# The last routed mixture of a two-layer cross-attention and expert kernel: its rows, router logits and slot numbers made in other places

## The edit

The `prepare` block is gone. For the first 14 tiles GpSimd makes the reciprocal deviations and the normalised rows between its steps of the second attention; TensorE transposes the 10 routed tiles between the attention's last steps and makes their logits in fp32 there. VectorE makes the last two tiles' rows after the attention. The one block that is left makes the six other tiles' logits, then the routed tiles' choice, and the dense rounds begin. The counting of slots is done by matmuls after the second round's first product, and the numbering is done on GpSimd, ahead of the scatters. The six other tiles' choice is made on VectorE inside the second dense round, the biases of those tiles are added after the dense rounds, and the routed results are added to X after the last rest round.

```diff
 # the second attention, TensorE, last steps
+        steps(pe, step, [(h + 1, NT - 5), (NT - 5, NT - 3), (NT - 3, NT - 1)])
+        ahead.transposes(pe, s_exp)
+        step(NT - 1, (NT - 1) % 2)
+        ahead.logits(pe, 0, s_xlo)
+        step(NT, NT % 2)
+        ahead.logits(pe, 1, s_xlo)
...
 # the second attention, GpSimd
+    def gpsimd(self, pool, probs, s_aggr):
+        pool.wait_ge(s_aggr, 8)
+        d.begin_on_gpsimd(pool, 0, made, 0)
+        probs(10, 0)
+        d.end_on_gpsimd(pool, 0, made, d.BEGIN)
+        self.normalise(pool, gp, range(0, 3), xn)
+        probs(11, 1)
...
+        probs(14, 0)
+        for h in self.retired:
+            pool.sem_clear(h)
+        probs(15, 1)
+        pool.wait_ge(s_aggr, 14)
+        d.on_gpsimd(pool, 2, made, 2 * d.LINKS)
+        self.normalise(pool, gp, range(Last.RT, NT - 2), xn)
...
 # the last mixture, TensorE
+                    for i, (ts, _, h, l) in enumerate(parts):          # the six other tiles' logits
+                        pe.wait_ge(s_xl, i + 1)
+                        for t in range(ts.start, ts.stop):
+                            cs = slice((t - ts.start) * P, (t - ts.start + 1) * P)
+                            for k in range(DK):
+                                last = product(nc, ps_l[:, t - RT, :], (h[:, k, cs], l[:, k, cs]), (rh[:, k, :], rl[:, k, :]), k == 0, k == DK - 1)
+                    last.then_inc(s_lg, 1)
                     for r in range(E + 1):
-                        if r == 1:
-                            warm(nc, g, ps_h[:, 1, 0, 0:D], 18)
...
-                        if r == 0:
+                        if r == 1:
+                            pe.wait_ge(s_sh, 1)
                             pe.wait_ge(s_both, 1)
-                            nc.tensor.matmul(ps_c[:, 0], g.before[:], both[:, 0:RT, :], start=True, stop=True)
-                            nc.tensor.matmul(ps_c[:, 1], g.ones[:], both[:, 0:RT, :], start=True, stop=True).then_inc(self.s_ct, 1)
+                            nc.tensor.matmul(ps_c[:, 0:RT, :], g.before[:], c.both, start=True, stop=False)
+                            nc.tensor.matmul(ps_c[:, RT, :], g.ones[:], c.both[:, 0, :], start=False, stop=False)
+                            for t in range(RT):
+                                to = RT - t - (t == 0)
+                                last = nc.tensor.matmul(ps_c[:, t + 1:t + 1 + to, :], g.ones[:], c.both[:, t:t + 1, :].to_broadcast([P, to, E]),
+                                                        start=False, stop=t == RT - 1)
+                            last.then_inc(self.s_ct, 1)
...
 # the last mixture, GpSimd: some thirty linked operations, then the scatters
+                    pool.wait_ge(self.s_cc, 1)
+                    self.slots(pool, places, chosen)
...
 # the last mixture, VectorE
-                    top_two(nc, g, dve, self.chain, self)
-                    v.tensor_tensor(both[:], self.is1[:], self.is2[:], ALU.add).then_inc(s_both, 1)
...
-                    self.slots(dve, ps_c)
+                    dve.wait_ge(s_lg, 1)
+                    self.chain.link(dve, v.tensor_reduce(b.mx[:], ps_l, AX.X, ALU.max))
+                    v.tensor_tensor(b.sh[:], ps_l, b.mx[:].to_broadcast([P, DT, E]), ALU.subtract).then_inc(s_sh, 1)
+                    top_two(nc, g, dve, self.chain, c)
+                    v.tensor_tensor(c.both, c.is1, c.is2, ALU.add).then_inc(s_both, 1)
...
+                        if r == 1:
+                            choose_here()
+                        if r == E - 2:
+                            self.tiles(dve)
...
-                    for r in range(E + 1):
+                    for r in range(AHEAD, E + 1):                      # AHEAD is 0
                         if r < E:
...
-                        if E - PARTS <= r < E:
-                            add_results(r - (E - PARTS))
+                            low_of_rest(r)
+                        if r > AHEAD:
+                            add_rest(r - 1)
+                    for i in range(PARTS):
+                        add_results(i)
```

More of the change, by code:

```diff
@@ L790, in second_setup, with attention @@
     return Stage(before.sync, tensor, before.gpsimd, vector, scalar, (s_blo, len(b_items)))
-def attention(nc, ctx, g, L, sem, after, deviation, opening):
+def attention(nc, ctx, g, L, sem, after, deviation, opening, ahead=None):
     T = f"at{L.n}_"
@@ L1030, in step @@
                 low_probs(t)
-            if static and NT - 3 <= t < NT - 1:
+            if static and ahead and t in ahead.AGGREGATED:
+                t0, t1 = ahead.AGGREGATED[t]
+                dve.wait_ge(s_bn, t1)
+                aggregate(t0, t1)
+            if static and not ahead and NT - 3 <= t < NT - 1:
                 wait(dve, s_bn, t)
                 aggregate(4 * (t - NT + 3))
-            if static and t == NT - 2:
+            if static and not ahead and t == NT - 2:
                 aggregate(8)
@@ L1037, in step, with aggregate @@
                 deviation.begin(dve, 0)
-            if static and t == NT - 1:
+            if static and not ahead and t == NT - 1:
                 deviation.finish(dve, 0)
-        def aggregate(t0):
-            for t in range(t0, t0 + 4):
+        def aggregate(t0, t1=None):
+            for t in range(t0, t1 or t0 + 4):
                 nc.vector.bn_aggr(g.mv[:, t, :], g.stats[:, t, :]).then_inc(s_aggr, 1)
@@ L1048, in vector @@
         low_probs(0)
+        if ahead:
+            steps(dve, step, [(1, 3), (3, 7), (7, 9), (9, 11), (11, 13), (13, 15), (15, NT + 1)])
+            dve.wait_ge(s_bn, NT)
+            aggregate(NT - 2, NT)
+            dve.wait_ge(s_aggr, NT)
+            ahead.vector(dve)
+            return
         steps(dve, step, [(1, 3), (3, NT - 3), (NT - 3, NT - 1), (NT - 1, NT + 1)])
@@ L1108, in step @@
                 exponentials(t + 1, 1 - q)
-            if static and t == NT - 1:
+            if static and not ahead and t == NT - 1:
                 nc.scalar.preload_act_table(ACT.Sqrt)
                 deviation.act(act, 0)
+            if static and ahead and t == NT - 1:
+                ahead.scalar(act)
             if not static or 0 <= t < NT:
@@ L1213, in top_two, with __init__, spare, rows @@
     choose(b.pro2, b.p2, b.i2, b.is2)
+class Choice:
+    def __init__(self, many, each, n):
+        self.n = n
+        self.ex, self.sh, self.pro, self.pro2, self.eq, self.tmp, self.far, self.both = (many() for _ in range(8))
+        self.mx, self.sm, self.inv, self.p1, self.p2, self.i1, self.i2 = (each() for _ in range(7))
+class Ahead:
+    AGGREGATED = {7: (0, 4), 8: (4, 8), 10: (8, 10), 14: (10, 14)}
+    EARLY = 4
+    def __init__(self, nc, ctx, g, m, L, w, sem, retired):
+        self.nc, self.g, self.m, self.w, self.sem, self.retired = nc, g, m, w, sem, retired
+        T, RT = "ah_", Last.RT
+        self.base, W = nc.sbuf_base, DK * L.hid
+        self.w1s, self.w2s = (ctx.enter_context(nc.sbuf_tensor(T + n, [P, 2, W], FP)) for n in ("w1s", "w2s"))
+        self.xf = ctx.enter_context(nc.sbuf_tensor(T + "xf", [P, DK, RT * P], FP))
+        at = RT * ROW
+        def spare(t, e):
+            nonlocal at
+            a = m.space[:, at:at + t * e].rearrange("p (t e) -> p t e", e=e)
+            at += t * e
+            return a
+        self.router = spare(DK, E)
+        self.choice = Choice(lambda: spare(RT, E), lambda: spare(RT, 1), RT)
+        is_it = spare(TOPK * RT, E).rearrange("p (c t) e -> p c t e", c=TOPK)
+        self.is_it, self.choice.is1, self.choice.is2 = is_it, is_it[:, 0], is_it[:, 1]
+        self.last_rows = spare(2, D)
+        self.later_rows = m.yo[:].rearrange("p q a d -> p (q a) d")
+        self.deviation = NewtonDeviation(nc, g, sem, T + "ln", (0, 8, RT, NT - 2, NT))
+        self.s_w, self.s_dev, self.s_xn, self.s_t, self.s_xf, self.s_lg = (
+            sem(T + n) for n in ("router_loaded", "deviations", "xn", "transposed", "x_copied", "logits"))
+        self.s_xn_last = sem(T + "last_xn")
+        self.s_w1d, self.s_w2d = ([sem(f"{T}{n}_loaded{q}") for q in range(2)] for n in ("w1", "w2"))
+    def rows(self, t):
+        if t < Last.RT:
+            return self.m.xn[:, t, 0:D]
+        return self.later_rows[:, t - Last.RT, :] if t < NT - 2 else self.last_rows[:, t - NT + 2, :]
+    def results(self, ps_s, ps_x):
+        RT = Last.RT
+        four = [ps_s[:, q].rearrange("p (k t) -> p k t", k=DK) for q in range(2)]
+        self.parts = ((four[0], 0, 4), (four[1], 4, 8), (four[0][:, :, 0:(RT - 8) * P], 8, RT))
+        self.ps_l = ps_x[:, 0:RT * E].rearrange("p (t e) -> p t e", e=E)
+    def sync(self, sp):
+        sp.dma_start(self.router, self.w["r"]).then_inc(self.s_w, 16)
+        for e in range(2):
+            sp.dma_start(self.w1s[:, e, :], self.w["w1"][e]).then_inc(self.s_w1d[e], 16)
+            sp.dma_start(self.w2s[:, e, :], self.w["w2"][e]).then_inc(self.s_w2d[e], 16)
+    def transposes(self, pe, s_exp):
+        pe.wait_ge(self.s_xn, Last.RT)
```

(174 more changed lines are left out.)

467 lines of the change are left out of this document (210 added, 257 removed).

## What the kernel has to compute

```python
x = x + _L1_xattn_ref(_layernorm(x), ctx, ...)
x = x + _L1_ffn_ref(_layernorm(x), router_w, w_in, b_in, w_out, b_out)

def _moe(x, router_w, w_in, b_in, w_out, b_out):        # E = 8 experts, K = 2, D = H = 256
    probs = jax.nn.softmax(x2 @ router_w, axis=-1)
    top_p, top_e = jax.lax.top_k(probs, K)
    ...                                                  # for every (token, chosen expert e):
    h = gelu(xd @ w_in[e] + b_in[e])
    y = (h @ w_out[e] + b_out[e]) * top_p
    out = zeros.at[token].add(y)
```

## Baseline

| what | value |
|---|---|
| median of 3 runs | 862.86 us (860.91 to 863.16) |
| profiled execution, its own time | 861.58 us |
| its span in the trace | 859.8 us |
| PE / DVE / ACT / POOL busy, share of the span | 91% / 74% / 53% / 29% |
| granted TensorE clock, mean | 0.971 of full speed |
| PE busy in 680 to 690, 690 to 700, 700 to 710 us | 6.05, 9.04, 7.37 us |
| PE busy in 740 to 750, 750 to 760, 760 to 770 us | 10.00, 10.00, 7.38 us |
| PE busy in 830 to 840, 840 to 850, 850 to 859.8 us | 7.38, 10.00, 5.08 us |

### Profiler output for the unedited kernel

How to read it: one execution, slowest core, us unless ns; L and a number is a source line. 1 busy time by engine, 2 the same in 40 slices (tenths; PEclk the granted TensorE clock), 3 DMA queues, 4 the chain that set the end, 5 groups by cost and what they waited for, 6 DMA issues and landing times. The chain is left out here.

```text
span 859.8 us, 17342 instructions
## 1 busy us (share of the span) xinstructions
PE 785.9 (91%) x5869; PEld 732.7 (85%) x5869; DVE 635.0 (74%) x1316; ACT 454.1 (53%) x981; POOL 246.2 (29%) x241
## 2 busy tenths in 40 slices
PE   7999999987979999999999999977999689989877
PEld 5878999986679999999999999946888547989767
DVE  3889999996784358878888865877777678766647
ACT  2743333342644577777777756633555452646543
POOL 4303322321025510233342343331322103504430
PEclk9999999998989999999999999997999889999999
DMA  8991000002122276677666669740000142433324
GB/s 235 329 278 32 1 0 2 0 1 91 69 74 100 100 235 230 235 244 233 215 223 219 204 180 305 259 96 25 1 1 1 46 164 80 148 105 113 102 91 165
DMA packets 59552, 112.41 MB, mean 131 GB/s; under 512 B 8610, under 2 KB 46596, under 8 KB 52964
## 3 DMA queue, kind: packets, MB, share of 16 engines
q1 hardware_dynamic: 47908, 94.00, 33.0%
q0 software_dynamic: 9408, 15.53, 7.5%
q10 hardware_dynamic: 2176, 2.10, 0.7%
HBM read 82.91 MB, written 28.70 MB: 130 GB/s over the span
## 5 line engine op out<-in xcount | busy, mean ns | idle before, releaser
L2238 POOL DMA_INDIRECT accumulated<-m_yo,m_token x39 | 78.7, 2017 | 184.1 <-ACT m_yo L2393 157.0
L143 PE MATMUL e_ps_o<-e_w2h,e_hh 128*128 128x256 f32 x440 | 122.7, 279 | 2.7 <-DVE e_hl L2439 2.7
L145 PE MATMUL e_ps_o<-e_w2h,e_hl 128*128 128x256 f32 x440 | 121.8, 277 | 0.0
L144 PE MATMUL e_ps_o<-e_w2l,e_hh 128*128 128x256 f32 x440 | 121.8, 277 | 0.0
L2373 ACT ACTIVATE e_hf<-e_ps_h,e_b1s 128x256 f32<-128x256 f32 (+1 forms) x248 | 98.0, 446 | 39.6 <-PE e_ps_h L145 28.9
L143 PE MATMUL e_ps_h<-e_xh,e_w1h 128*128 128x256 f32 x384 | 110.8, 289 | 5.6 <-issue 5.6
L1124 POOL TENSOR_TENSOR at_pr<-at_pr,at_inv 128x1168 f32<-128x1168 f32 (+2 forms) x48 | 58.8, 1239 | 184.0 <-DVE at_inv L963 184.0
L144 PE MATMUL e_ps_h<-e_xl,e_w1h 128*128 128x256 f32 x384 | 108.4, 282 | 0.0
L145 PE MATMUL e_ps_h<-e_xh,e_w1l 128*128 128x256 f32 x384 | 108.1, 282 | 0.0
L143 PEld LDWEIGHTS e_ps_o<-e_w2h,e_hh 128*128 128x128 f32 x440 | 82.7, 188 | 3.3 <-DVE e_hl L2439 3.2
L2439 DVE TENSOR_TENSOR e_hl<-e_hf,e_hh 128x512 fp32r<-128x512 f32 (+1 forms) x124 | 71.4, 625 | 18.7 <-ACT e_hh L2379 18.7
(11 more groups left out here) (430 smaller groups left out, 2211.6 us busy)
## 6 DMA issues: line engine op xcount, KB each, us to landing
e_w1s<-in_m_w SPq DMA_DIRECT2D x24, 1024.0 KB, 4.9
e_w2s<-in_m_w SPq DMA_DIRECT2D x24, 1024.0 KB, 7.1
slots_in<-zero SPq DMA_DIRECT2D x20, 258.0 KB, 8.8
e_xin<-slots_in SPq DMA_DIRECT2D x16, 258.0 KB, 4.7
last_slots_in<-zero SPq DMA_DIRECT2D x14, 258.0 KB, 8.9
d_xin<-last_slots_in SPq DMA_DIRECT2D x10, 258.0 KB, 2.8
d_results<-last_results SPq DMA_DIRECT2D x10, 256.0 KB, 5.0
as_wk<-in_a_wk SPq DMA_DIRECT2D x4, 512.0 KB, 8.5
```

Of the source, the lines that this page charges most:

```text
L143: nc.tensor.matmul(out, lh, rh, start=start, stop=False)
L144: nc.tensor.matmul(out, lh, rl, start=False, stop=False)
L145: return nc.tensor.matmul(out, ll, rh, start=False, stop=stop)
L2238: nc.gpsimd.indirect_dma_start(out=g.acc, out_offset=bass.IndirectOffsetOnAxis(ap=token[:, n, a:a + 1], axis=0), in_=yo[:, q, a, :], in_of ...
```

## Expected

The prediction took the scatters' landing and the read of the first slots to release the routed tiles, with the adds lengthening the end. Its sum was 862.9 - 4.5 + 6 = 864.4 us, range 857 to 871 us.

## Timing with the edit

The kernel now needs 1.3% more time.

The changed kernel took 874.65 us (median of 4 runs, 870.39 to 877.24) where the kernel before took 862.56 us (4 runs): a ratio of 1.013, 95% interval 1.0099 to 1.0161. It is slower by 1.3%, clear of the noise. The profiled execution has a span of 872.2 us where it was 859.8.

The account below looks back on a forecast made before the run.

Parts of the forecast that it names:

- The attention ends 1.5 us later: End of the attention: TensorE's inserted transposes were to make it end 1.5 us later.
- Of the 23.7 us from the last statistics to the choice, 16 stay: Attention's last statistics to the routed tiles' choice: 16 of 23.7 us were to stay, the choice falling near 700.5 us.
- From the choice to the first scatter, 17 to 18 us: Choice to first scatter, with count and GpSimd's numbering: 17 to 18 us instead of 12.6, scatters beginning near 718 us.
- The twenty scatters take 36.7 us as before: GpSimd's twenty scatters beside the dense rounds: expected to take the same 36.7 us as before.
- The scatters, and no longer the dense rounds, release the routed tiles, at 760.5 us: Start of routed tiles: scatters' landing and the 3.2 us first-slot read decide, near 760.5 us; before, dense rounds, 764.4.
- the routed tiles end 4.5 us earlier: End of the routed tiles: about 4.5 us earlier, with the second read's hole gone and some lower clock after idling.
- The adds at the end cost about 6 us: Behind the last rest round: five parts of two adds, 0.6 to 0.7 us each, on VectorE, about 6 us more.
- The strongest way to the other side: Scatters meeting fewer weight loads: 1.4 us each, routed tiles some 9 us earlier, 856 us; faster had chance 0.28.
- the forecast's own dense rounds: Dense rounds before the routed tiles: expected to end near 753 us, no longer last.

## Afterwards

### Why the prediction missed

The main cause of the loss of 1.3%: the routed tiles now wait for the scatters, not for the dense rounds. In the changed kernel the dense rounds, with the biases' matmuls that now follow them, end 75.5 us after the attention's last statistics, 6 us earlier than before, but the scatters start 7.5 us later and take 3.5 us longer, so that TensorE stands still for 12.7 us and the first routed tile starts 6.8 us later. Behind it, ten adds that stood between the rest rounds now stand after the last one, for 6.4 us more. With the adds put back between the rounds alone the time was 1.0062 of that before. With the choice and the count moved ahead alone, the first routed tile came 7.1 us earlier and the time was 1.0086; some 2 of the 7 us are a stretch of full clock that this run had, since with the adds back as well the first routed tile came 4.9 us earlier and the time was 1.0035. With both, the bias rows read early and GpSimd freed at the block's end, the kernel was faster than before, 0.9943.

Point by point:

- *The attention ends 1.5 us later.* Right: 1.1 us.
- *Of the 23.7 us from the last statistics to the choice, 16 stay (two tiles' rows, a block start, six tiles' transposes and logits, the choice).* This is the step that failed: 23.8 us stayed, 4.3 for the rows, 4.4 for the block's start, 10.4 for the transposes and logits and 4.7 for the choice. VectorE was done with the rows at 688.1 us. Then the block's end waited until 692.3 us for GpSimd's drain, 3.9 us longer than for any other engine; with the late GpSimd work moved to VectorE the block started 3.3 us earlier. Then TensorE had half its clock, and the 36 small matmuls of the six tiles' logits were 0.213 us apart, 7.7 us in all; where a run had full clock there, they were 0.111 us apart. And VectorE, idle for 6.3 us, waited for those logits before it made a choice that does not need them: with the two put in the other order the choice came 6.7 us earlier. (The forecast's own terms, 682.4 + 16 + 1.5, put the choice at 699.9 us and not at the 700.5 that it names.)
- *From the choice to the first scatter, 17 to 18 us.* Too little: 19.7 us, where it had been 12.3. Of these, 3.5 stand before the count (low weights, then the second round's first product), 2.7 are the count (24 passes; before the change 4, in 0.6 us), and 12.2 are GpSimd's numbering, from 714.25 to 726.44 us (10.8 on VectorE before); the rest is copies and the first issue. No run made this stretch much shorter: with the count moved ahead of the dense rounds it took 19.0 to 21.1 us, as the count then waited for the six other tiles' logits and ran at half clock. Numbering on VectorE again was not tried.
- *The twenty scatters take 36.7 us as before.* Wrong: 40.3 us. Reads of 2.8 MB of bias rows had moved into their stretch; with them read before the weights the scatters took 34.7 us, and 37.8 in the run that undid four parts at once.
- *The scatters, and no longer the dense rounds, release the routed tiles, at 760.5 us.* The mechanism was right and the time was 11.5 us off: 9.3 us from the late start (some 7 up to the choice and 2 behind it) and 3.5 from the slower scatters, less 1.3 at the landing and the read. So "the routed tiles end 4.5 us earlier" had the wrong sign; the last matmul ended 6.0 us later, at 862.06 us for 856.03.
- *The adds at the end cost about 6 us.* Right: 6.4 us.
- *The strongest way to the other side, scatters of 1.4 us each.* It did not come about: 2.0 us each. By the forecast's own dense rounds, which were to end near 753 us, it could not have started the routed tiles 9 us before 760.5 either.

The forecast was slower, and it was; it was to lose 1.5 us and lost 12, for the one term that was counted as a gain of 4.5 us was a loss. That it said slower rested on the adds alone.

### What to carry to other kernels

When a chain moves off one engine, follow it to the consumer that is released last, and price each link where it now stands: which other work is ahead of it in that engine's order, at which clock, and beside which transfers. A stage that ends earlier brings nothing when another one releases its consumer; here 6 us of earlier dense rounds turned into a wait. Work that fills the gaps between rounds can be free there, as the adds were (20.2 us for the rest rounds with and without them), and costs its full length once it stands at the end. Before a gain is read from one trace, compare the granted clock on that very stretch: here 2 us of a gain of 7 were the clock.

### What the runs showed of the hardware that was not expected

- GpSimd's drain at the end of a block was long: 5.9 us after its last row at 686.4 us in the changed kernel, and 7.0 us (673.4 to 680.4 us) in the kernel before, where nothing waited for it. No busy time shows it; it is read from waits on the line that ends the block.
- A normalised row tile (128x256) took 1.23 us on GpSimd and 0.40 us on VectorE, three times as long; with 14 of them beside its other work GpSimd was busy for 18.3 of the 20 us from 650 to 670 us in the changed kernel.
- GpSimd's small operations took two to three times as long while VectorE subtracted two tiles that both lie in SBUF: 0.61 and 0.56 us at 714.88 and 716.17 us, beside such subtractions at 714.70 and 715.95 us, where the same two took 0.24 and 0.23 us in a run that had no such subtraction beside them. The Trainium skill, "SBUF — State Buffer", section "Who interferes with whom", states that a VectorE instruction with two inputs in SBUF contends with a GpSimd instruction that reads SBUF, because they share a read port; this trace agrees, 0.61 us for 0.24 us.
